# First loads from ScalarE's queue at once, and centering on GpSimd, in a gated attention and FFN kernel

## The edit

The four scale vectors go out on SP's queue, then x tiles 0 and 1 and the gains; behind them SP's queue holds only the turns until the loads of granule 24 on. ScalarE issues granules 0 to 7, x tiles 2 to 7 and granules 8 to 11 before its first computation, granules 12 to 15 after its `scale(6, 7)`, and granules 16 to 23 after `tile_center(7)`. GpSimd centers granules 0 to 23, in lots between its rstd steps. The order of the first groups, of ScalarE's and VectorE's work and the warming matmuls change too.

```diff
--- before.py
+++ after.py
@@ -172,8 +172,8 @@
         half = MT // 2
 
 
-        first_groups = [(0, 0), (0, 1), (1, 0), (1, 1), (0, 2), (1, 2), (0, 3), (1, 3), (0, 4), (0, 5), (1, 4),
-                        (0, 6), (1, 5), (0, 7), (1, 6), (1, 7)]
+        first_groups = [(0, 0), (0, 1), (0, 2), (0, 3), (0, 4), (1, 0), (0, 5), (1, 1), (0, 6), (1, 2),
+                        (0, 7), (1, 3), (1, 4), (1, 5), (1, 6), (1, 7)]
 
         def g1(b, c, m):
 
@@ -280,32 +280,14 @@
                     .then_inc(xt_turned[q % 2], 16)
 
 
+            for i, t in ((S1, x1_scale), (S2, x2_scale), (Z1, x1_zp), (Z2, x2_zp)):
+                sp.dma_start(pc(i), t.rearrange("(a b) -> a b", a=1).broadcast_to([P, 1])).then_inc(scale_in, 16)
             load_x(0)
-
-            sp.wait_ge(scale_in, 16 * 4)
             load_x(1)
             for i, t in ((GA, g_attn), (GF, g_ffn), (KS, kw_scale)):
                 sp.dma_start(pc(i), t.rearrange("(a b) -> a b", a=1).broadcast_to([P, 1])).then_inc(gain_in, 16)
-            for g in range(4, 8):
-                load_ctx(g)
-            turn_tile(0)
-            load_ctx(8)
-            load_ctx(9)
-            load_x(2)
-            load_ctx(10)
-            turn_tile(1)
-            for g in range(11, 16):
-                load_ctx(g)
-            load_x(3)
-
-            for L in (2, 3, 4):
+            for L in range(MT):
                 turn_tile(L)
-            load_ctx(16)
-            load_ctx(17)
-            for L in (5, 6, 7):
-                turn_tile(L)
-                load_ctx(2 * L + 8)
-                load_ctx(2 * L + 9)
             for g in range(24, 28):
                 load_ctx(g)
             load_kw(0)
@@ -448,8 +430,23 @@
                 pool.wait_ge(pool_step, n + 4)
                 gt(w[:, 3:4], w[:, 0:1], mv2[:, p, 0:1], ALU.mult).then_inc(w2_ready, 1)
 
+            def centered(*gs):
+
+                for g in gs:
+                    C, j = divmod(g, NG)
+                    if j == 0 and C == 2:
+
+                        pool.wait_ge(y_ready, a2_users_done(0))
+                        pool.wait_ge(*summed_up(0))
+                    pool.wait_ge(c_scaled, g + 1)
+                    nc.gpsimd.tensor_scalar(A2[:, C % 2, j * GK:(j + 1) * GK, :], cq(g, g % 4), 1.0, pc(N2),
+                                            ALU.mult, ALU.add).then_inc(a2_first, 1)
+
+            pool.wait_ge(center_ready, 1)
+            beside = {0: (0, 1), 1: (2, 3, 4, 5), 2: (6, 7), 5: (8, 9), 6: (10, 11), 7: range(12, 3 * NG)}
             for L in range(MT):
                 rstd1(L, L % 2, 4 * L)
+                centered(*beside.get(L, ()))
             for T in range(2):
                 rstd2(T, T, 4 * (MT + T))
             at = 4 * (MT + 2)
@@ -476,11 +473,24 @@
 
         @block.scalar
         def _(act):
-            for i, t in ((S1, x1_scale), (S2, x2_scale), (Z1, x1_zp), (Z2, x2_zp)):
-                act.dma_start(pc(i), t.rearrange("(a b) -> a b", a=1).broadcast_to([P, 1])).then_inc(scale_in, 16)
-            for g in range(4):
-                act.dma_start(stage[:, g], ctx_t[0, :, g * GK:(g + 1) * GK, 0:W]).then_inc(ctx_arrived[g], 16)
-
+            def load_first(g):
+
+                if g >= ROUND:
+                    act.wait_ge(c_scaled, g - ROUND + 1)
+                c, j = divmod(g, NG)
+                arrived = far_arrived[g % ROUND - NEAR] if in_far(g) else ctx_arrived[g % NEAR]
+                act.dma_start(staged(g), ctx_t[0, :, j * GK:(j + 1) * GK, c * W:(c + 1) * W]).then_inc(arrived, 16)
+
+            def load_x(m):
+
+                act.dma_start(X[:, m, :], x_t[0, m]).then_inc(x_first[m], 16)
+
+            for g in range(NG):
+                load_first(g)
+            for m in range(2, MT):
+                load_x(m)
+            for g in range(NG, ROUND):
+                load_first(g)
             act.wait_ge(scale_in, 16 * 4)
             act.wait_ge(recip_ready, 1)
 
@@ -572,29 +582,31 @@
                     nc.scalar.activation(KW[:, t, :], kw_u8[:, t, :], ACT.Copy, scale=kw_factor(t),
                                          saturate=False).then_inc(kw_ready, 1)
 
-            def load_x(m):
-
-                act.dma_start(X[:, m, :], x_t[0, m]).then_inc(x_first[m], 16)
-
-
-            scale(0, 1, 2, 3, 4)
+            scale(0, 1, 2, 3)
             act.wait_ge(gain_in, 16 * 3)
             nc.scalar.activation(par[:, TA:TF + 1], par[:, GA:GF + 1], ACT.Tanh).then_inc(tanh_ready, 1)
             act.wait_ge(center_ready, 1)
             tile_center(0)
-            scale(5, 6, 7, 8)
+            scale(4, 5)
             tile_center(1)
-            scale(9, 10, 11, 12, 13, 14, 15)
-            load_x(4)
-            tile_center(2)
-            load_x(5)
-            load_x(6)
-            load_x(7)
-            for L in range(3, MT):
+            scale(6, 7)
+            for g in range(ROUND, ROUND + NEAR):
+                load_first(g)
+            for L in range(2, 5):
                 tile_center(L)
+            scale(8)
+            tile_center(5)
+            scale(9, 10)
+            tile_center(6)
+            scale(11, 12)
+            tile_center(7)
+            for g in range(ROUND + NEAR, 2 * ROUND):
+                load_first(g)
+            scale(13, 14, 15)
             scale(*range(16, 28))
+            convert_kw(*range(0, 8))
             quantized(3)
-            convert_kw(*range(0, KT - 4))
+            convert_kw(*range(8, KT - 4))
             for q in range(NC):
                 hi(0, 0, q, 0)
                 convert_kw(KT - 4 + q)
@@ -701,21 +713,18 @@
 
 
 
-            WARM = {(0, 1): 85, (1, 0): 40}
-
             def keep_warm(n):
 
                 for _ in range(n):
                     nc.tensor.matmul(corr[:, NC - 1, 0:P], ones[:, :], ones[:, :], start=True, stop=True)
 
-            pe.wait_ge(*a2(4))
-            keep_warm(110)
+            pe.wait_ge(*a2(6))
+            keep_warm(60)
+            column_sums(0)
             for c, m in first_groups:
-                if (c, m) in WARM:
-                    keep_warm(WARM[c, m])
                 product1(0, c, m)
-                if (c, m) in ((1, half - 1), (1, MT - 1)):
-                    column_sums(0 if m < half else 1)
+                if (c, m) == (1, 0):
+                    column_sums(1)
             for b in range(B):
                 for c in range(2 if b == 0 else 0, NC):
                     for m in range(MT):
@@ -849,18 +858,6 @@
                 ts(xq[:, L % 2], X[:, L, :], w1[:, L % 2, 2:3], w1[:, L % 2, 3:4],
                    ALU.mult, ALU.add).then_inc(u_rounded, 1)
 
-            def centered(*gs):
-
-                for g in gs:
-                    C, j = divmod(g, NG)
-                    if j == 0 and C == 2:
-
-                        dve.wait_ge(y_ready, a2_users_done(0))
-                        dve.wait_ge(*summed_up(0))
-                    dve.wait_ge(c_scaled, g + 1)
-                    ts(A2[:, C % 2, j * GK:(j + 1) * GK, :], cq(g, g % 4), pc(N2), None, ALU.add)\
-                        .then_inc(a2_first, 1)
-
             def acc_zero(C):
 
 
@@ -969,41 +966,26 @@
 
             stats_of(0)
             centers()
-            centered(0, 1, 2, 3)
+            stats_of(1)
             tile_round(0)
-            stats_of(1)
-            centered(4, 5, 6, 7)
             tile_round(1)
-            centered(8, 9)
+            gains()
+
+            taken = {2: 0, 3: 1, 4: 1, 5: 1, 6: 1, 7: 1}
+            done = 0
             stats_of(2)
-            gains()
-            for L in range(2):
-                row_beta(L, L, L)
-            centered(10, 11)
-            tile_round(2)
-            centered(12, 13, 14, 15)
-            row_beta(2, 2, 0)
-            stats_of(3)
-            stats_of(4)
-            take1(0, 0, 0)
-            take1(0, 0, 1)
-
-            taken = {3: 1, 4: 2, 5: 2, 6: 1, 7: 0}
-            done = 2
-            for L in range(3, MT):
+            for L in range(2, MT):
+                if L + 1 < MT:
+                    stats_of(L + 1)
                 tile_round(L)
-                if L + 2 < MT:
-                    stats_of(L + 2)
-                if L > 3:
-                    row_beta(L - 1, L - 1, (L - 1) % 2)
+                row_beta(L - 2, L - 2, L % 2)
                 for c, m in first_groups[done:done + taken[L]]:
                     take1(0, c, m)
                 done += taken[L]
+            row_beta(6, 6, 0)
             row_beta(7, 7, 1)
             for c, m in first_groups[done:]:
                 take1(0, c, m)
-                if (c, m) == (0, MT - 1):
-                    centered(*range(2 * NG, 3 * NG))
             for c in range(3):
                 scale_corr(c)
             groups(0, 2, range(MT))
```

## The program it belongs to

```python
def fake_quant(x, scale, zp):
    q = jnp.clip(jnp.round(x / s + z), QMIN, QMAX)
    return (q - z) * s
...
x = x + jnp.tanh(g_xattn[0]) * matmul(fake_quant(_layernorm(x)), fake_quant(ctx_4096))
x = x + jnp.tanh(g_ffn[0]) * scale * einsum('bsi,if->bsf', x_ei(_layernorm(x)), kernel)
```

## The kernel as it stood

| what | value |
|---|---|
| median of three runs | 737.4 us |
| the profiled execution | 738.03 us |
| its span | 736.2 us |
| TensorE matmul busy | 699.1 us (95%) |
| VectorE, ScalarE, GpSimd busy | 365.8, 239.8, 55.4 us |
| moved by DMA, 10 to 20 us | 378 GB/s |
| moved by DMA, 50 to 60 us | 387 GB/s |
| TensorE clock granted, 20-30, 30-40, 50-60, 60-70 us | 0.92, 0.91, 0.78, 0.53 |

### One profiled run, no edit

The page is one execution under the profiler, slowest core; times in us unless marked ns, Lnnn a source line. Parts: engine busy times, 40 slices in busy tenths (PEclk is TensorE's granted clock), DMA queues, the critical chain, the costliest instruction groups (busy, mean ns, idle before and its releaser), DMA issues.

```text
span 736.2 us, 9194 instructions
## 1 busy us (share of the span) xinstructions
PE 699.1 (95%) x3411; PEld 323.4 (44%) x3411; DVE 365.8 (50%) x662; ACT 239.8 (33%) x266; POOL 55.4 (8%) x171
## 2 busy tenths in 40 slices
PE   0885999999999999999999999999999999999997
PEld 0642444444444444444444444444444444444443
DVE  3568443966554655655323566767432432432201
ACT  3642629945641443442104284401111101101000
POOL 1113000010110110110000000000010110110000
PEclk9996999999999999999999999999999999999999
DMA  7899879005583965966542463004242232232311
GB/s 284 256 336 233 211 280 327 16 1 86 143 215 101 226 163 127 222 164 170 122 136 85 102 229 115 1 0 69 47 108 48 74 105 45 78 103 39 88 57 58
DMA packets 126917, 96.98 MB, mean 132 GB/s; under 512 B 104224, under 2 KB 104224, under 8 KB 122912
## 3 DMA queue, kind: packets, MB, share of 16 engines
q1 hardware_dynamic: 124640, 90.20, 45.5%
q10 hardware_dynamic: 2240, 6.29, 2.3%
HBM read 54.53 MB, written 16.78 MB: 97 GB/s over the span
## 4 chain that ended last, share of the span: by engine, by line
PE 91%; DMA 6%; SPq 1%; ACT 1%; ACTq 0%; issue 0%; DVE 0%
PE Y L697 60%; PE Y L670 28%; DMA KW<-in_ctx 2%; PE corr L686 2%; DMA A1T<-XT 2%; DMA stage<-in_ctx 1%; DMA par<-in_L_xattn_x_zp 1%; SPq L251 0%; ACT XT L540 0%; SPq L264 0%; ACTq L577 0%; ACTq L480 0%; SPq L288 0%; ACT cq L501 0%; ACT XT L501 0%
## 5 line engine op out<-in xcount | busy, mean ns | idle before, releaser
L697 PE MATMUL Y<-KW,XT 128*128 128x512 fp8e4 x2048 | 443.3, 379 | 0.0
L697 PEld LDWEIGHTS Y<-KW,XT 128*128 128x128 f16 x2048 | 197.9, 98 | 238.0
L670 PE MATMUL Y<-A,A1T 128*128 128x512 bf16 x1024 | 227.6, 384 | 15.1 <-DMA A1T<-XT 13.1
L670 PEld LDWEIGHTS Y<-A,A1T 128*128 128x128 bf16 x1024 | 100.6, 99 | 139.6 <-issue 17.0
L926 DVE SCALAR_TENSOR_TENSOR X<-Y,par,X 128x512 f32<-128x512 f32 (+1 forms) x64 | 48.0, 750 | 207.2 <-PE Y L697 207.2
L565 ACT ACTIVATE hl<-X,w 128x512 f16<-128x512 f32 (+1 forms) x64 | 51.7, 809 | 230.3 <-DMA XT<-hl 143.0
L794 DVE BATCH_NORM_STATS2 bn<-X 128x6 f32<-128x512 f32 (+1 forms) x128 | 78.9, 678 | 2.0 <-issue 1.6
L919 DVE SCALAR_TENSOR_TENSOR X<-Y,par,X 128x512 f32<-128x512 f32 x64 | 47.3, 744 | 43.5 <-PE Y L670 43.5
L941 DVE TENSOR_TENSOR hl<-xn,hl 128x512 f16<-128x512 f32 x64 | 44.3, 692 | 44.4 <-ACT hl L565 42.9
L551 ACT ACTIVATE a<-uq,par 128x512 bf16<-128x512 uint8 x32 | 23.0, 720 | 129.1 <-DVE uq L827 123.8
L501 ACT ACTIVATE cq<-stage,par 128x1024 uint8<-128x1024 f32 x44 | 52.1, 1226 | 12.9 <-DVE A L861 11.3
(11 more groups left out here) (51 smaller groups left out, 167.5 us busy)
## 6 DMA issues: line engine op xcount, KB each, us to landing
stage<-in_ctx SPq DMA_DIRECT2D x44, 512.0 KB, 5.9
out<-X SPq DMA_DIRECT2D x15, 1024.0 KB, 4.5
X<-in_x SPq DMA_DIRECT2D x12, 1024.0 KB, 6.7
KW<-in_ctx SPq DMA_DIRECT2D x16, 512.0 KB, 5.7
X<-in_x ACTq DMA_DIRECT2D x4, 1024.0 KB, 9.6
KW<-in_L_ffn_kernel SPq DMA_DIRECT2D x2, 2048.0 KB, 11.4
stage<-in_ctx ACTq DMA_DIRECT2D x4, 512.0 KB, 8.2
XT<-hl SPq DMA_TRANSPOSE x64, 3.2
```

The source lines that it names most:

```text
L670: last = nc.tensor.matmul(Y[y % 4][:, :], A1T[:, t, m, :], A2[:, C % 2, t, :], start=(t == 0), stop=(t == KT - 1))
L697: last = nc.tensor.matmul(Y[q % 4][:, :], XT[:, p, t // UK, h, t % UK, :], KW[:, t, q * W:(q + 1) * W], start=(t == 0 and h == 0), stop=(t ...
```

## Expected

TensorE's first sixteen groups were taken to fix the end: granule 15 near 74 us, then 38.6 us to 112.6 us, plus 2.6 us for the clock, 115.2 us against 115.1 us, no change; 736 us, between 721 and 747 us.

## On the chip

The edit cost 2.9% of the run time.

The changed kernel takes 758.2 us (median of four runs, 756.6 to 759.7) against 737.1 us before (median of four as well, 734.5 to 738.8): slower by 2.9% (ratio 1.0289, 95% interval 1.0252 to 1.0327). Its profiled execution has a span of 756.9 us, 20.7 us over the 736.2 us before.

What follows compares the result with a forecast made beforehand.

Steps and rivals of the forecast that it cites:

- A turn under load lands late, near 45 us for the first one: First turn of a tile of A1T: ready near 20 us, landing near 45 us instead of 28.4 us.
- Turns land as the loads in flight run out, by 48 us at 378 GB/s: DMA queues at the start: 16 MB of loads over at about 48 us, a turn landing only as they run out.
- the 13.6 us turn before: Kernel before: an A1T turn landed 13.6 us after issue, usually 4.6 us; read as waiting for four x loads, 4 MB.
- Chunk 0 and its column sum are ready before the first turn lands, so they cost nothing: Start of the attention product: chunk 0 and its column sum ready by the first turn's landing near 45 us, costing nothing.
- From the first turn to granule 15, 29 us: ScalarE's six more tiles, eight granules, eight issues and turn waits put granule 15 about 29 us later, near 74 us.
- the way from granule 15 to the end of the sixteen groups: TensorE behind granule 15: remaining groups and one sum, 38.6 us, ending the stage at 112.6 us before the clock term.
- the sum itself: End of TensorE's first sixteen groups: terms gave 115.2 us against 115.1 us before, read as no change.
- The clock: TensorE in the stall: a second fall of its clock costs about 2.6 us.
- GpSimd's price: Centering on GpSimd: hidden for chunk 0, about 1.5 us added behind granule 15, even at four times VectorE's price.
- the bound of 3 us: GpSimd's price for a granule, in no row, taken at four times VectorE's 0.75 us.
- The slower way named: Strongest way to a slower kernel: turns wait for all 16 MB, first at 52 us, end 743 us; slower 0.30.

## Review

### Why the prediction was wrong

Forecast were 736 us in a range of 721 to 747 us; it came to 758.2 us. The changed kernel is slower because ScalarE scales granules 8 to 15 (the eight pieces of chunk 1 of ctx) between and behind the centerings of tiles 5 to 7, and each of these waits for the others' work, while the product of chunk 1 with row tile 0, group (1,0), stands sixth in TensorE's order with everything behind it held up. TensorE waited 15.9 us for those granules between 74 and 93 us. The kernel before has that group even earlier, as the third, but scales the same granules ahead of tile 2, the last of them by 48.7 us. With all loads and the order of groups left as changed and only those granules scaled ahead of tile 2, and centered accordingly, the kernel took 741.3 us (ratio to before 1.0053, 1.0034 to 1.0073) instead of 758.2 us.

- **A turn under load lands late, near 45 us for the first one.** Right in kind, 9.8 us short: it was issued at 40.5 us and landed at 54.8 us. The forecast had the first turn ready near 20 us. In fact ScalarE's eighteen issues kept ScalarE until 32.4 us, the last ten of them for 24.2 us. The landing does not hang on that: with ten of the loads issued by SP, ScalarE was free at 11.9 us, the turn went out at 31.65 us and landed at 55.2 us, and the kernel took 760.7 us.
- **Turns land as the loads in flight run out, by 48 us at 378 GB/s.** The rate did not hold: DMA had moved 14.1 MB by 40 us, but 173 GB/s in the next 10 us, with the first turns out. The reading of the 13.6 us turn before was too simple as well. With x tiles 4 to 7 held back until ScalarE had scaled granule 7, the kernel took 763.9 to 779.9 us; in the run of 779.9 us the first turn went out at 28.9 us and took 40.3 us, with 6 MB of loads issued just behind it, and DMA moved only 56 to 191 GB/s from 50 to 70 us.
- **Chunk 0 and its column sum are ready before the first turn lands, so they cost nothing.** Right. The late start of the product costs little by itself, though it was 10 us later than forecast. Before, TensorE had done four groups by 64.3 us, 13.8 us of work. After, it began at 54.8 us with the first column sum already done (3.45 us). Up to there 51.3 us are lost, against 50.5 us before up to 64.3 us. With granules 8 to 15 early, the kernel that starts at 54.6 us comes within 3.4 us of the kernel before. In the changed kernel the late turn does cost, since the way to granule 15 begins with it.
- **From the first turn to granule 15, 29 us.** This is the term that failed most: it was 40 us, 54.8 to 94.8 us. The forecast added ScalarE's own work and turns of 4.6 us, and put the waits for VectorE at nothing. They were 12.9 us, 3.1 and 1.5 us for tiles 4 and 5 and 4.1 us each for tiles 6 and 7. It left out that GpSimd, which now centers granules, also makes each tile's rstd, and in its order granules 8 to 11 stand ahead of the rstd steps of tiles 6 and 7. So, ahead of the two waits of 4.1 us, VectorE waited 2.8 and 5.5 us for GpSimd, which had waited for ScalarE. With those four granules moved behind the steps the kernel took 751.0 us (ratio 1.0179, 1.0162 to 1.0196), 7 us less, of which up to 1.1 us may be an earlier start of the product that the edit does not explain. With the 9.8 us of the late turn the two misses make 20.8 us; the way from granule 15 to the end of the sixteen groups took 39.2 us where 41.2 us were forecast, and 1.8 us were lost behind it. Together that is 20.6 of the 22.2 us between 736 and 758.2 us; most of the rest is in the sum itself, which found no change but gave 736 us, where the time before is 737.1 us.
- **The clock.** One more fall in the stall was in the sum at 2.6 us. The granted clock was 0.50 from 80 to 90 us, which is the 1.2 GHz level, and 0.68 from 90 to 100 us. Of the 79.2 us from 54.8 to 134.0 us, 58.7 us are the seventeen blocks of 3.45 us and 16.9 us are waits; 3.6 us are left for the clock and for smaller gaps.
- **GpSimd's price.** A granule costs 1.12 us there against 0.75 us on VectorE, well under the bound of 3 us that was used. The price is nearly hidden, as forecast: with only the centering moved to GpSimd in the kernel before it took 739.3 us against 737.5 us (ratio 1.0022, 1.0013 to 1.0032). What cost time in the changed kernel is the place of the granules among GpSimd's steps. Giving the centering back to VectorE there brought 756.4 us (ratio 1.0247, 1.0227 to 1.0266), because VectorE's own order then held tile 2 back by 5 us. The Trainium skill, "GPSIMD Engine Reference", section 3.1, says of an elementwise body that "For k ≤ 2 the body is RD/WR-port-bound at 1.03 cyc/elem"; if this operation is such a case, that is an estimate of 0.88 us for 1024 elements at 1.2 GHz. The traces' 1.12 us is the figure to use.
- **The slower way named.** It had turns wait for all 16 MB, the first at 52 us and an end of 743 us. The turn came later still, at 54.8 us; the end missed by 15 us, since the chain behind it was kept at 29 us.

The order of the groups and the fewer warming matmuls were not tried alone. Both are still in the kernel that took 741.3 us, so with the late start they cost no more than the 3.4 us that are left there, unless one of them hides a gain. The loss beyond the first stage, 1.8 us of 20.7 us, was not followed up; the trace after shows one wait of TensorE for VectorE there, 1.5 us at 443.9 us, which the trace before does not have.

### What to carry to other kernels

When work moves to an engine that already makes a small value for others, write down the orders of all engines beside each other and look for a ring: here granules of 1.1 us placed ahead of rstd steps of some 1.3 us cost 6 to 7 us, since they waited for the very engine that waited for the steps. A stage that starts late may cost little (3.4 us here), and a group that stands early in TensorE's order and needs the last item of a long chain may cost nearly all of the loss (17 of 21 us here); put the item early in its engine's order. Putting the group late instead was not tried. A DMA issue is not free for the engine that makes it once much is in flight, and a transposing DMA is better kept apart from bulk loads of either queue: the fastest turns took 4.2 us, and the slowest of each kernel, beside loads, 13.6 to 40.3 us.

### What the runs showed of the hardware

**Issues hold the engine.** Ten loads that ScalarE issued with 6 MB issued ahead of them kept it 24.2 us, 2.4 us each, against 0.6 us for each of the first four. With those ten moved to SP, SP was held instead: its four issues of granules 8 to 11 took 15.9 us.

**Loads and turns slow each other.** In the changed kernel DMA moved 404 GB/s from 30 to 40 us and 173 GB/s from 40 to 50 us, when the first turns went out, at a busy share that did not fall (1.02 and 1.14). The first turn took 14.3 us there, and the fastest one later 4.2 us. The Trainium skill, "DMA: Bandwidth & Descriptors", section "Queues, rings and completion order", says that an engine takes turns between its queue rows packet by packet. The trace after has 18,276 packets under 512 B up to 130 us, nearly all of the eight turns, over 2,000 each, which fits a turn that gets on only a small packet at a time beside large ones, but no run here isolates it.

**GpSimd and VectorE shut each other out.** VectorE's rounding of a tile (float32 to uint8) took 1.28 us alone and 2.14 us when GpSimd was centering a granule, as at 74.17 us above. The granule at 66.70 us, beside the rounding of tile 5, took 2.09 us instead of 1.12 us, and a step of 0.19 us on one column took 1.16 us beside a rounding. With the centering on VectorE all eight roundings of the first batch took 1.28 to 1.35 us. The Trainium skill, "SBUF — State Buffer", section "SBUF: two separate sides", describes a port pair of the two engines that one instruction holds to its end while the other waits, for VectorE instructions in a 2-port mode; the trace agrees with such a wait, as the longer times are within 0.2 us of an instruction's own time and the rest of the other's. The trace does not show which mode VectorE was in.
